# Cross-attention and mixture of experts on eight cores: the head taken slice by slice, and the mean of h from running sums

**Trace summary.** One profiled execution on the slowest core, in us unless ns is written; L12 is line 12 of the kernel. 1 busy time (PEld: TensorE's weight loads), 2 busy tenths in 40 slices (PEclk: granted clock), 3 DMA queues, 4 the chain that ended last, 5 costly groups with the idle time before them and its releaser, 6 DMA issues.

```text
span 164.5 us, 2233 instructions; the slowest of 8 cores (146.9 to 164.5 us)
## 1 busy us (share of the span) xinstructions
PE 155.7 (95%) x869; PEld 110.8 (67%) x869; DVE 117.3 (71%) x138; ACT 93.5 (57%) x95; POOL 1.9 (1%) x18
## 2 busy tenths in 40 slices
PE   0979999999998999999999999999999999999993
PEld 0427568766764777777777777777777777777782
DVE  1356468999568757959879596995959779595331
ACT  3163630965885797668476665966668477620110
POOL 3000000000001000000000000000000000000000
PEclk9999888888888888888888888888888888888888
DMA  4999999993049999999999999999999100000001
GB/s 113 240 295 269 405 349 337 349 327 128 0 143 303 281 311 315 353 345 341 355 339 359 339 355 357 339 337 357 349 345 351 80 0 0 0 0 4 0 0 50
DMA packets 6387, 39.11 MB, mean 238 GB/s; under 512 B 830, under 2 KB 1030, under 8 KB 2154
## 3 DMA queue, kind: packets, MB, share of 16 engines
q1 hardware_dynamic: 6378, 38.98, 70.7%
HBM read 38.77 MB, written 0.20 MB: 237 GB/s over the span
## 4 chain that ended last, share of the span: by engine, by line
PE 89%; DMA 5%; DVE 2%; SPq 1%; issue 1%; ACT 0%
PE g_bank L904 21%; PE u_bank L904 21%; PE y_bank L925 19%; PE v_bank L762 6%; DMA ck<-in_ck 5%; PE s_bank L789 4%; PE k_bank L748 4%; PE acc_bank L808 3%; PE at_bank L915 3%; PE q_bank L731 3%; PE g_bank L954 1%; PE lg_bank L954 1%; SPq L301 1%; PE s_bank L819 1%; PE k_bank L738 1%; PE k_bank L773 1%
## 5 line engine op out<-in xcount | busy, mean ns | idle before, releaser
L530 DVE TENSOR_TENSOR w_lo<-raw,w_hi 128x2048 fp32r<-128x2048 f32 x33 | 74.6, 2282 | 0.1
L377 ACT ACTIVATE w_hi<-raw 128x2048 fp32r<-128x2048 f32 x29 | 55.4, 1915 | 12.5 <-PE y_bank L925 9.9
L691 DVE TENSOR_TENSOR a_lo<-at_bank,a_hi 128x400 fp32r<-128x400 f32 x11 | 6.3, 575 | 19.2 <-ACT a_hi L500 19.2
L500 ACT ACTIVATE a_hi<-at_bank 128x400 fp32r<-128x400 f32 x11 | 5.6, 505 | 24.8 <-PE at_bank L915 24.8
L925 PE MATMUL y_bank<-w_hi,a_hi 128*100 128x512 f32 x40 | 17.4, 435 | 0.0
L925 PE MATMUL y_bank<-w_lo,a_hi 128*100 128x512 f32 x40 | 17.3, 433 | 0.0
L925 PE MATMUL y_bank<-w_hi,a_lo 128*100 128x512 f32 x40 | 17.3, 433 | 0.0
L904 PE MATMUL u_bank<-w_hi,h_hi 128*100 128x512 f32 x44 | 16.0, 449 | 0.0
L904 PE MATMUL g_bank<-w_hi,h_hi 128*100 128x512 f32 x44 | 15.4, 436 | 0.3 <-ACT h_hi L484 0.3
L904 PE MATMUL u_bank<-w_lo,h_hi 128*100 128x512 f32 x44 | 15.3, 433 | 0.0
L904 PE MATMUL g_bank<-w_hi,h_lo 128*100 128x512 f32 x44 | 15.3, 433 | 0.0
(11 more groups left out here) (133 smaller groups left out, 189.6 us busy)
## 6 DMA issues: line engine op xcount, KB each, us to landing
raw<-in_w_moe SPq DMA_DIRECT2D x33, 1024.0 KB, 11.0
ck<-in_ck SPq DMA_DIRECT2D x4, 448.0 KB, 7.2
w_q<-in_w_qv SPq DMA_DIRECT2D x2, 512.0 KB, 11.0
w_v<-in_w_qv SPq DMA_DIRECT2D x2, 512.0 KB, 13.5
x_sb<-in_x SPq DMA_DIRECT2D x1, 200.0 KB
out<-x SPq DMA_DIRECT2D x2, 100.0 KB
gate_w<-in_gate SPq DMA_DIRECT2D x1, 32.0 KB, 13.1
```

The costliest lines, as they stand in the source:

```text
L377: nc.scalar.activation(part(u, 0)[:, :, :], raw[raw_index(u)][:, :, :], ACT.Copy).then_inc(hi_made, 1)
L500: nc.scalar.activation(a_parts[j % 2][0][:, :, :].rearrange("p k t -> p (k t)"), at_bank[:, j % 2, 0:FT * N], ACT.Copy).then_inc(a_hi_made, 1)
L530: nc.vector.tensor_tensor(part(u, 1)[:, :, :], raw[raw_index(u)][:, :, :], part(u, 0)[:, :, :].bitcast(F32), ALU.subtract).then_inc(lo_mad ...
L691: nc.vector.tensor_tensor(a[1][:, :, :].rearrange("p k t -> p (k t)"), at_bank[:, j % 2, 0:FT * N], a[0][:, :, :].bitcast(F32).rearrange(" ...
```

**Starting point.**

| what | us |
|---|---|
| time, median of 3 runs | 150.38 |
| profiled execution, span of its slowest core (7), granted TensorE clock 0.830 | 164.5 |
| same execution, span of core 0, granted clock 1.000 | 146.9 |
| core 0, 50 to 147 us: TensorE busy / VectorE busy / ScalarE busy | 94.15 / 81.04 / 64.23 |
| core 0, 90 to 105 us: TensorE busy / VectorE busy | 15.00 / 13.70 |
| core 0, head: key products idle until a slice of ck lands, 4 waits | 3.7 |
| core 0, head: the transposes of x on TensorE (4) | 0.87 |
| core 0, head: ScalarE copies two slices of c to hi / two of wk | 0.81 / 1.04 |
| core 0, head: VectorE makes lo of two slices of c / two of wk | 0.91 / 1.23 |

**Computes.**

```python
# per core: x [100, 512], ctx [361, 512]; 32 heads of 16; 16 experts of width 352, 6 chosen
def attention(x, context):
    q = x @ Wq.T
    k, v = interleaved halves of context @ [Wk; Wv].T
    q, k = rmsnorm(q), rmsnorm(k)                       # per head
    return softmax(q @ k.T * 16 ** -0.5) @ v            # per head
def ffn(h):
    scores = softmax(h @ gate_w.T)                      # top 6 of 16, weights cw
    return sum(cw[:, e] * (silu(h @ w_gate[e].T) * (h @ w_up[e].T)) @ w_down[e].T for e in range(16))
x = x + attention(layernorm(x), ctx)
x = x + ffn(layernorm(x))
```

**Modification.** The `ck` slices 0 and 1 are issued ahead of x. Splits in the head are made slice by slice (one of four) where they were made by halves. TensorE takes, per slice, the native product of the first key tile and then the split products of the tiles 1 and 2, and turns x behind the third slice's native product. Eight warm-up products run without waiting for x, where five waited for it; four run before h is turned, where eight did. One piece of the third value tile's products moves ahead. The transfer of unit 5 is issued when unit 4 has landed, that of unit 6 when unit 5 has. After attention, the product with the reciprocal sums also adds up its row; as x minus its mean is still in `xhat`, h minus its mean is `xhat` plus attention minus attention's mean. The statistics for the variance come later, over all columns; the lo part of h is made from `ht` in SBUF; `split_lo(4)` comes behind the gate's chain.

```diff
@@ sync (DMA queue)
-            sp.dma_start(x_sb[:, :], x_in).then_inc(head_in, 16)
             for k in range(KT):
+                if k == KT // 2:
+                    sp.dma_start(x_sb[:, :], x_in).then_inc(head_in, 16)
                 sp.dma_start(ck[:, k, :], ck_in[:, k, :]).then_inc(ck_landed[k], 16)
...
+                if RAW_CK <= u < RAW:
+
+                    sp.wait_ge(raw_in[u - 1], 16)
                 sp.dma_start(raw[i][:, :, :], w_moe[3 * j + which]).then_inc(raw_in[i], 16)
@@ scalar (ScalarE); context_hi, key_weights_hi, value_weights_hi now take one slice k
-            context_hi(0)
-            key_weights_hi(0)
-            context_hi(1)
-            key_weights_hi(1)
+            for k in range(KT):
+                context_hi(k)
+                key_weights_hi(k)
+                if k == KT // 2:
+                    sc.wait_ge(xt_done, 1)
+                    nc.scalar.activation(xt[:, :, :].rearrange("p k t -> p (k t)"), v0_bank[:, 0:KT * N], ACT.Copy).then_inc(xt_made, 1)
             squares(0)
             squares(1)
             squares(2)
             value_weights_hi(0)
             value_weights_hi(1)
             squares(3)
+            value_weights_hi(2)
+            value_weights_hi(3)
             rsqrt_guess(0)
+            copy_v(1)
             keys_turned(0)
             query_turned()
-            copy_v(1)
             copy_v(0)
...
-            for i in range(2):
-                ks = slice(i * KT // 2, (i + 1) * KT // 2)
-
-                sc.wait_ge(h_lo_made, i + 1)
                 nc.scalar.activation(ht[:, ks, :].rearrange("p k t -> p (k t)"), ht_bank[:, i, 0:KT // 2 * N], ACT.Copy).then_inc(ht_made, 1)
@@ vector (VectorE)
-                nc.vector.tensor_tensor(x1[:, cols].rearrange("p (h d) -> p h d", d=HD), acc[:, :, 0:HD],
-                                        o_inv[:, heads].unsqueeze(2).broadcast_to([N, len(groups) * GH, HD]), ALU.mult).then_inc(o_normed, 1)
-                dve.wait_ge(o_normed, b + 1)
-                nc.vector.tensor_tensor(x1[:, cols], x1[:, cols], x_in_sb[:, cols], ALU.add).then_inc(x1_made, 1)
-                dve.wait_ge(x1_made, b + 1)
-                nc.vector.bn_stats(stats_h[:, b, :], x1[:, cols]).then_inc(bn_h, 1)
+                nc.vector.scalar_tensor_tensor(x1[:, cols].rearrange("p (h d) -> p h d", d=HD), acc[:, :, 0:HD], 1.0,
+                                               o_inv[:, heads].unsqueeze(2).broadcast_to([N, len(groups) * GH, HD]), ALU.mult, ALU.mult,
+                                               accum_out=added[:, b:b + 1]).then_inc(o_normed, 1)
...
+            for k in range(KT // 2):
+                context_lo(k)
+                key_weights_lo(k)
             dve.wait_ge(head_in, 16)
             nc.vector.bn_stats(stats_x[:, :], x_in_sb).then_inc(bn_x, 1)
...
-            context_lo(0)
-            key_weights_lo(0)
-            context_lo(1)
-            key_weights_lo(1)
+            for k in range(KT // 2, KT):
+                context_lo(k)
+                key_weights_lo(k)
...
             value_weights_lo(0)
             value_weights_lo(1)
             sums(3)
+            value_weights_lo(2)
+            value_weights_lo(3)
             newton_steps(0)
...
-            for b in range(OUTS):
-                outputs(b)
-
-            dve.wait_ge(bn_h, OUTS)
+
+            first, second = slice(0, D // 2), slice(D // 2, D)
+            outputs(0)
+            dve.wait_ge(o_normed, 1)
+            nc.vector.tensor_scalar(mo[:, 0:1], added[:, 0:1], 1.0 / D, None, ALU.mult).then_inc(mo_made, 1)
+            dve.wait_ge(mo_made, 1)
+            nc.vector.scalar_tensor_tensor(hc[:, first], xhat[:, first], mo[:, 0:1], x1[:, first], ALU.subtract, ALU.add).then_inc(z_made, 1)
+            nc.vector.tensor_scalar(xhat[:, second], xhat[:, second], mo[:, 0:1], None, ALU.subtract).then_inc(z_made, 1)
+            outputs(1)
+            outputs(2)
+            dve.wait_ge(o_normed, OUTS)
+            nc.vector.tensor_scalar(mo[:, 1:2], added[:, 1:2], added[:, 2:3], 1.0 / D, ALU.add, ALU.mult).then_inc(mo_made, 1)
+            dve.wait_ge(mo_made, 2)
+            dve.wait_ge(z_made, 2)
+            nc.vector.tensor_scalar(hc[:, first], hc[:, first], mo[:, 1:2], None, ALU.subtract).then_inc(hn_made, 1)
+            nc.vector.scalar_tensor_tensor(hc[:, second], xhat[:, second], mo[:, 1:2], x1[:, second], ALU.subtract, ALU.add).then_inc(hn_made, 1)
...
+            dve.wait_ge(hn_made, 2)
+            nc.vector.bn_stats(stats_h[:, :], hc[:, :]).then_inc(bn_h, 1)
+            hidden_lo(0)
...
+            hidden_lo(1)
+            nc.vector.tensor_tensor(x1[:, :], x1[:, :], x_in_sb, ALU.add).then_inc(x1_made, 1)
...
             nc.vector.tensor_scalar(cw[:, :], pexp[:, :], rstd_hb[:, 1:2], None, ALU.mult).then_inc(cw_made, 1)
+            split_lo(4)
@@ tensor (TensorE)
+            def project_keys(k):
+
+                for n, (a, b) in enumerate(HI_CASES):
+                    pe.wait_ge(wk_hi_made, k + 1)
+                    if a == 1:
+                        pe.wait_ge(c_lo_made, k + 1)
+                    if b == 1:
+                        pe.wait_ge(wk_lo_made, k + 1)
+                    for t in range(1, MTS):
+                        r0, rows = MT[t]
+                        last = nc.tensor.matmul(projected(ITEMS.index(("k", t))), c_parts[a][:, k, r0:r0 + rows], wk_parts[b][:, k, :],
                                                 start=(k == 0 and n == 0), stop=(k == KT - 1 and n == 2))
...
-            pe.wait_ge(head_in, 16)
-            keep_warm(5, at_bank[:, 1, :])
...
+            keep_warm(8, at_bank[:, 1, :])
             for k in range(KT):
...
-            project_first_keys()
-            project_k(1, range(KT // 2))
-            project_k(2, range(KT // 2))
-            project_k(1, range(KT // 2, KT))
-            project_k(2, range(KT // 2, KT))
+                project_first_keys(k)
+                if k == KT // 2:
+                    turn_x()
+                project_keys(k)
             project_q()
-            project_v(1, range(KT // 2))
-            project_v(0, range(KT // 2))
+            for k in range(KT // 2):
+                project_v(1, [k])
+                project_v(0, [k])
             project_v(1, range(KT // 2, KT))
             project_v(0, range(KT // 2, KT - 1))
+            project_v(2, range(1))
             turn_projected(0)
             turn_projected(3)
...
-            keep_warm(8, g_bank[:, 1, :])
+            keep_warm(4, g_bank[:, 1, :])
```

More of the change, by code:

```diff
@@ L70, in xattn_moe_program @@
     CASES = [(0, 0), (0, 1), (1, 0)]
+    HI_CASES = [(0, 0), (1, 0), (0, 1)]
     RAW, RAW_LATER = 7, 2
@@ L103, in xattn_moe_program @@
         x1 = sb("x1", [N, D])
-        xhat = sb("xhat", [N, D])
+        xhat, hc = sb("xhat", [N, D]), sb("hc", [N, D])
         ht = sb("ht", [P, KT, N])
         h_parts = [sb("h_hi", [P, KT, N], F32R), sb("h_lo", [P, KT, N], F32R)]
-        stats_h, mv_h, rstd_hb = sb("stats_h", [N, OUTS, 6]), sb("mv_h", [N, 2]), sb("rstd_hb", [N, 2])
+        stats_h, mv_h, rstd_hb = sb("stats_h", [N, 6]), sb("mv_h", [N, 2]), sb("rstd_hb", [N, 2])
+        added, mo = sb("added", [N, OUTS]), sb("mo", [N, HALVES])
         top_l, top_s = sb("top_l", [N, 8]), sb("top_s", [N, 8])
@@ L205, in xattn_moe_program @@
         o_inv_made, o_normed, x1_made = sem("o_inv_made"), sem("o_normed"), sem("x1_made")
+        mo_made, z_made = sem("mo_made"), sem("z_made")
         bn_h, var_h, rstd_h, hn_made = sem("bn_h"), sem("var_h"), sem("rstd_h"), sem("hn_made")
@@ L320, in _ @@
                 elif i == RAW_V:
-                    sp.wait_ge(wv_lo_made, 2)
+                    sp.wait_ge(wv_lo_made, KT)
                 elif i == RAW_Q:
@@ L325, in _ @@
                     sp.wait_ge(kq_done, len(ITEMS))
-                    sp.wait_ge(c_lo_made, 2)
+                    sp.wait_ge(c_lo_made, KT)
+                if RAW_CK <= u < RAW:
+                    sp.wait_ge(raw_in[u - 1], 16)
                 sp.dma_start(raw[i][:, :, :], w_moe[3 * j + which]).then_inc(raw_in[i], 16)
@@ L431, in copy_acc, with context_hi, key_weights_hi, value_weights_hi @@
                                      ACT.Copy).then_inc(acc_copied, 1)
-            def context_hi(i):
-                ks = slice(i * KT // 2, (i + 1) * KT // 2)
[L435 to L451, removed]
-            context_hi(0)
-            key_weights_hi(0)
-            context_hi(1)
-            key_weights_hi(1)
+            def context_hi(k):
+                sc.wait_ge(ck_landed[k], 16)
+                nc.scalar.activation(c_parts[0][:, k, :], ck[:, k, D:D + M + M % 2], ACT.Copy).then_inc(c_hi_made, 1)
+            def key_weights_hi(k):
+                sc.wait_ge(ck_landed[k], 16)
+                nc.scalar.activation(wk_parts[0][:, k, :], ck[:, k, 0:D], ACT.Copy).then_inc(wk_hi_made, 1)
+            def value_weights_hi(k):
+                sc.wait_ge(wv_in[2 * k // KT], 16)
```

(106 more changed lines are left out.)

**Outcome.** Slower: a run takes 1.0% more time than it did.

The changed kernel took 152.09 us (median of 8 executions) against 150.17 us before. In two of the eight, 162.5 and 163.2 us, two cores were granted a clock of 0.82; they are left out of the ratio, and the median of the other six is 151.84 us. The ratio is 1.0102, interval 1.0064 to 1.0139: about 1.5 us slower, where 146.9 us was forecast. The profiled execution took 151.92 us.

What follows compares the result with a forecast made beforehand. TensorE was taken to bound the kernel, without a gap in the experts' stage. 150.4 us less 2.2 (head) and 1.0 (middle), with some 0.3 more from x, gave 146.9 us, range 145.4 to 148.9 us.

Steps and rivals of the forecast that it cites:

- A gain reaches the end only if the first expert product starts earlier, and then it reaches it whole: Experts' stage: TensorE has no gap on an undisturbed core, so an earlier first expert product shortens the whole time equally.
- Head: Before the query's products: split products run between slice landings; query 2.7 us earlier, near 14.9 us, 2.2 us passing through attention.
- 0.3 us for x: Head: some 0.3 us more gained from x behind the first slices.
- Mean of h: Between last turned sums and experts: x addition, statistics and aggregate go, smaller steps come in; 1.0 us less.
- The strongest way to the other side: Head: early warm-up leaves a gap, first slices at half rate, extra instructions delay splits; 150.8 us; slower given 0.06.

**Why the prediction was wrong.**

The main cause of the measured outcome is the new pacing of the transfers of units 5 and 6, on top of an experts' stage that starts earlier. With the pacing taken out of the changed kernel, and nothing else, it took 148.59 us where the changed kernel took 150.95 us and the kernel before 149.86 us on the same chip, all at full clock. The pacing alone, put into the kernel before, cost nothing (ratio 1.0015, 0.9978 to 1.0052).

- **"A gain reaches the end only if the first expert product starts earlier, and then it reaches it whole", as TensorE has no gap in the experts' stage.** This is the step that failed. The first expert product did start earlier, at 44.2 us on core 3 and 45.6 us on core 6 where it was 47.7 us. But the stage behind it has a second limit, the stream of weights: once both cores of a pair stream, each gets 331 to 340 GB/s, so a 1 MB unit takes about 3.1 us to land, and TensorE takes about 3.0 us for it (99.2 us for 33 units where nothing stalls). What counts is the time from the first expert product to the last landing. About 81.5 us of it cost nothing; before used 77.7 us, the changed kernel's core 6 86.3 us, and its stage took 104.5 instead of 99.2 us. TensorE without a gap was read as TensorE alone in charge; the margin behind it was never measured.
- **The pacing was given no price.** The prediction did not mention it. Units 5 and 6 are each issued when the unit before has landed, so the queue runs empty twice: on core 6 no packet started from 35.0 to 37.2 us and from 42.0 to 44.8 us. Unit 5 landed 6.7 us after it was issued, and as the queue is in order the wait for unit 5 also held back the units behind it, until 42.3 us, 2 us after the last scores that they waited for. The neighbour had restarted first and took 393 to 430 GB/s from 42 to 46 us. Core 6's last unit landed 6.5 us later than on core 0 before (131.9 against 125.4 us). The Trainium skill, "HBM Reference", "Specifications (TRN2)", says that the two cores of a pair share a domain's bandwidth, with about 358 GB/s each when both stream and about 425 GB/s for one alone. This trace agrees: 331 to 340 GB/s with both streaming, and 393 and 430 GB/s on the core whose neighbour moved 8 and 180 GB/s. That would fit with one core of each pair paying, but no run here let one core of a pair stream alone.
- **The way from late weights to TensorE.** ScalarE copies raw weights several units ahead, in program order, before the small copy `a_hi` that TensorE waits for next. So lateness counts for a unit that TensorE doesn't need yet: core 6 lost 0.87 us at 123.6 us to an `a_hi` whose input had been ready since 120.0 us.
- **Head: too generous.** The query was forecast for 14.9 us. Core 3 met that (14.98 us, where it was 17.59 us), but over all eight cores it was 15.7 us on average, against 17.6 us with before's head: 1.9 us and not 2.7. The values kept the gain only where their weights had landed: at 17.5 us on core 3, at 18.9 us on core 6, where they started 1.3 us earlier than before and not 2.6. The first expert product of all cores lay at 48.0 us on average with before's head and mean (and the pacing), at 46.7 us with the new mean alone and at 45.6 us with head and mean without the pacing: 1.1 us from the head, where 2.2 us plus 0.3 us for x were summed. Without the pacing the last two cores to start the experts were core 1 (46.3 us, first slice at half rate, query at 17.31 us) and core 5 (46.2 us, value weights landed at 18.4 us, and 0.95 us of TensorE standing near 40 us for nothing that the profile shows). Four of the eight cores stood so, 0.5 us on average over all. Without the pacing the kernel gained 1.5 us by its ratio of 0.9897, where 3.5 us were forecast; this mis-sized term is 1.4 us of the 2.0 us between. A dip of the clock is in it too: in three of the four executions the slowest core had a mean granted clock of 0.988 and ended 0.8 to 1.0 us behind the slowest at full clock; before's full-clock executions have no core under 0.997.
- **Mean of h: right.** Forecast 1.0 us; alone it gave a ratio of 0.9919 (0.988 to 0.9957), 1.2 us. The stretch from the last turned sums to the first expert product fell from 3.93 to 2.62 us.
- **The strongest way to the other side** was named as first slices at half rate behind a gap after the early warm-up products. It is there, but not on the core that set the time. In the changed kernel, cores 1 and 5 waited 0.93 and 0.53 us for the first slice, its native product took 2.08 and 2.07 us instead of 1.13 us, and the query started at 17.04 and 17.10 us; they ended at 146.3 and 148.8 us. The slowest core, 6 (150.1 us), had no such gap (native product 1.33 us).

**What to carry to other kernels.**

An engine without a gap shows what bounds the stage now, not how close the next limit is: measure the slack of the stream behind it (here from the first product to the last landing, 77.7 of some 81.5 us) before giving that engine work earlier. A wait that holds a transfer back in an in-order queue lets the queue run empty (1.4 to 3.0 us without a packet here, each time), also holds back all that is queued behind it, and is priced by when the last of those lands. When cores in a pair share a memory, look at both: one may gain all that was planned while the other pays, and the slower one is the time.

**What the runs showed of the hardware that was not expected.**

- A pair of cores doesn't restart evenly. A lag of 2.2 us in unit 5 (40.1 and 42.3 us) became 4.7 us in unit 7 (48.5 and 53.3 us), and the later core, which restarted last, had the longer pause: 2.8 us without a packet before unit 6, where its neighbour had 1.5 us. So it was in all four pairs (2.6 to 3.0 against 1.4 to 1.5 us). In the experts' stage the lag stayed (127.5 and 131.9 us for the last unit).
- The same kernel, without the pacing, ran on one chip at a granted clock of 0.82 in the mean on four or more cores in all five executions (162.6 to 163.1 us). In the profiled one it was all eight cores, and the clock fell to 0.81 between 10 and 11 us, with TensorE busy without a gap from about 5 us on. On another chip, with TensorE as full from 8 to 13 us, it was granted 0.99 to 1.00 and took 147.5 to 148.8 us in all four. The kernel before, too, lost clock in 11 of 15 executions on the first chip and in 1 of 12 on the other. What decides between them, the runs don't show.
- In one execution of the changed kernel cores 0 and 1 were granted 0.82 while the next two cores, 2 and 3, had 1.00.
- TensorE's first products can run at half rate for 4 to 5 us: on core 1 without the pacing, after a gap of 0.54 us behind the warm-up products, the first pair of native products took 2.08 us and pairs of split products 1.06 us until about 10 us, 0.63 us from 11.3 us on. The trace's record of the granted clock starts at 10.2 us on that core, with 1.00; what it was before isn't recorded. The gap doesn't decide it: on core 4 of the changed kernel one of 0.67 us did nothing of the kind (1.13 us, clock on record from 3.9 us), and core 2 without the pacing had no gap and took 1.99 us (on record from 7.1 us).
- On one core of the changed kernel TensorE stood almost still from 40.1 to 41.9 us, and the granted clock was 0.50, the 1.2 GHz level, from 42.1 to 45.5 us. On core 1 of the same execution it stood for 2.33 us and the clock stayed at 1.00.
- A running sum on VectorE (`accum_out`) comes as an instruction of its own, 0.08 us, behind a product that took as long as before (0.42 us for 100x256, 0.29 us for 100x128).
